# A hybrid of convolution, attention and experts: 64 by 32 tiles, and the residual in the centre tap

## The diff under test

Pieces 1 to 3 no longer use the float32 `centring` matmul. With xn = (x - mean)/deviation per group, x = deviation * xn + mean; so the centre tap of these pieces becomes `conv_centred + centring * deviation`, made anew for each image by VectorE, split into two float16 parts (one more pair of matmuls a piece), and the centred mean is added as VectorE empties the bank. Variances, keys and values are made in tiles of 64 rows and 32 columns, one row half (`j`) at a time. The padded image is laid with even and odd columns apart, so that the moving columns are contiguous; keys lie in order, so that a score block reads 128 contiguous ones; 3136 keys take the place of 3200 columns. Almost all places in `AT` are new.

```diff
-        keys, values_t = sb("keys", [P, GROUP_KEYS]), sb("values_t", [P, GROUP_KEYS])
+        keys, values_t = sb("keys", [P, 2, T]), sb("values_t", [P, KB * U])
-MW = -(-KEYS // MC // 2) * 2
+MW = S // MC
...
+    "taps": (-2.1187,),
-    "var": (-1.4424, -1.2529),
+    "var_k": (-1.2034, -1.1956),
+    "var_v": (-1.1609, -1.1608),
-    "key": (-1.2380, -1.2215),
+    "key": (-1.1816, -1.1803),
-    "value": (-1.1165, -1.0222),
+    "value": (-1.1233, -1.0657),
...
+        def column(shift):
+            first = shift % 2 * (PADW // 2) + shift // 2
+            return slice(first, first + QUADS)
...
+                        elif kind == "taps":
...
+                            v.scalar_tensor_tensor(tap_whole[:], centring[:], deviation[:, par:par + 1], conv_centred[:, TAPS // 2, :], ALU.mult, ALU.add).then_inc(tap_chain, 1)
+                            dve.wait_ge(tap_chain, 2 * n + 1)
+                            v.tensor_copy(centre_tap[:, par, 0, :], tap_whole[:]).then_inc(tap_chain, 1)
+                            dve.wait_ge(tap_chain, 2 * n + 2)
+                            v.tensor_tensor(centre_tap[:, par, 1, :], tap_whole[:], centre_tap[:, par, 0, :], ALU.subtract).then_inc(taps_ready, 1)
...
-                                v.tensor_copy(piece(xn, p), c_bank[:, 0:T]).then_inc(residual_ready, 1)
+                                v.tensor_scalar(piece(xn, p), c_bank[:, 0:T], centred_mean[:, par:par + 1], None, ALU.add).then_inc(residual_ready, 1)
...
-                            parts_of = key_parts[:].rearrange("p a (i b) -> p a i b", i=U)
-                            v.tensor_tensor(parts_of[:, 1], keys[:].rearrange("p (b i) -> p i b", i=U), parts_of[:, 0], ALU.subtract).then_inc(key_low_ready, 1)
+                            v.tensor_tensor(key_parts[:, 1, j, :], keys[:, j, :], key_parts[:, 0, j, :], ALU.subtract).then_inc(key_low_ready, 1)
...
+                def by_pieces(bank, j, weights, tile):
+                    for p in range(PIECES):
+                        done = mm(bank[p * U:(p + 1) * U, 0:T], weights, piece(tile, p)[j * C:(j + 1) * C, :], start=True, stop=True)
+                    return done
+
+                def by_quarters(bank, j, weights, tile):
+                    rows = slice(j * C, (j + 1) * C)
+                    mm(bank[j * U:(j + 1) * U, VW:VW + U], weights, tile[rows, KFULL * P:HALF], start=True, stop=True)
+                    for q in (*range(j + 1, GROUP), *range(j + 1)):
+                        done = mm(bank[q * U:(q + 1) * U, 0:VW].rearrange("u (b i) -> u b i", i=U), weights, by_quarter(tile, rows)[:, q], start=True, stop=True)
+                    return done
...
+                            row = [(conv_centred if p else conv_st)[:, dy * 3 + dx, :] for dx in range(3)]
+                            shifts = [0, 1, 2]
+                            if p and dy == 1:
+                                row[1:2] = [centre_tap[:, par, 0, :], centre_tap[:, par, 1, :]]
+                                shifts = [0, 1, 1, 2]
+                            for dx, weights in zip(shifts, row):
                                 for j in range(2):
...
-                                done = mm(into, weights[:, dy * 3 + dx, :], chunks[:, :, dy:dy + CR, j + dx:j + dx + HW - 1:2],
-                                              start=dy + dx == 0, stop=p == 0 and dy + dx == 4)
+                                    done = mm(into, weights, chunks[:, :, dy:dy + CR, column(j + dx)], start=dy + dx == 0, stop=dy + dx == 4)
...
-                                        done = mm(c_bank[j * C:(j + 1) * C, 0:T], centring[:, j * C:(j + 1) * C], piece(xr[:, par, :], p), start=False, stop=True)
...
-                            for r in range(2):
-                                done = mm(bank[r * C:(r + 1) * C, 0:T], var_block[:].rearrange("p j u -> p (j u)"), sq[:, r, :], start=True, stop=True)
+                            pe.wait_ge(sq_ready, PIECES * (n + 1))
+                            (by_pieces if kind == "var_k" else by_quarters)(bank, j, block[rows, j * C:j * C + U], sq).then_inc(x_filled[use.bank], 1)
...
-                                done = mm(into[:, 0:T], ks[par][0:KS + 2, k:KEYS:KB], queries, start=True, stop=True)
+                                done = mm(into[:, 0:T], ks[par][0:KS + 2, key_at(k):key_at(k) + P], queries, start=True, stop=True)
```

More of the change, by code:

```diff
@@ L30 @@
 QCOLS = (QB + 1) * P
[L31 to L34, removed]
+KFULL = HALF // P
+KREST = HALF - KFULL * P
+KB = 2 * KFULL + 1
+REST_ROWS = 2 * KREST
+VW = KFULL * U
 MC = 7
-MW = -(-KEYS // MC // 2) * 2
+MW = S // MC
 GROUP = P // U
@@ L98 @@
[L98 to L121, removed]
+    "load": (-3.6867,),
+    "stats": (-3.4682, -3.4027, -3.2665, -3.1939),
+    "moments": (-3.1391,),
+    "pair": (-3.0783,),
@@ new lines @@
+    "root": (-3.0370,),
+    "taps": (-2.1187,),
+    "shift": (-2.9691,),
+    "norm": (-2.9296, -2.8132),
+    "mask": (-2.7969, -2.6450),
+    "high": (-2.7977, -2.7650),
+    "low": (-2.5638, -2.5491),
+    "part_move": (-2.3612,),
+    "conv": (-2.1222, -2.0981, -2.0809, -1.9930, -1.9723, -1.9565, -1.8354, -1.8232, -1.8231, -1.7594, -1.7576, -1.7519),
+    "residual": (-2.0606, -1.9319, -1.8114, -1.7497),
+    "mean": (-1.7885,),
+    "centre": (-1.7909,),
+    "square": (-1.7452, -1.6884, -1.6475, -1.4900),
@@ new lines @@
+    "var_own": (-1.7194,),
+    "var_k": (-1.2034, -1.1956),
+    "var_v": (-1.1609, -1.1608),
+    "rstd_own": (-1.6775,),
+    "rstd_k": (-1.2469, -1.1872),
+    "rstd_v": (-1.0701, -1.0223),
+    "own": (-1.3759,),
+    "base": (-1.0649,),
+    "query": (-1.2064,),
+    "query_high": (-1.2827,),
+    "query_low": (-1.3208,),
+    "key": (-1.1816, -1.1803),
+    "key_scale": (-1.2283, -1.1939),
+    "key_high": (-1.1623, -1.1607),
+    "key_low": (-1.1134, -1.0894),
+    "key_move": (-0.7828,),
@@ new lines @@
+    "max_rest": (-0.6410,),
+    "top_rest": (-0.7028,),
+    "max_turn": (-0.4074,),
+    "top_turn": (-0.6527,),
+    "row_max": (-0.4854,),
+    "row_part": (-0.2841,),
+    "row_rest": (-0.1848,),
+    "row": (-0.2210,),
+    "score": (0.0143, 0.0177, 0.0653, 0.0949, 0.1581, 0.2043, 0.2217, 0.2233, 0.2472, 0.2580, 0.2969, 0.3499, 0.3997, 0.4304, 0.4379, 0.5470,
+         0.5744, 0.6002, 0.6491, 0.6813, 0.7235, 0.7566, 0.7581, 0.7962, 0.8052),
+    "exp": (0.0282, 0.0569, 0.1126, 0.1322, 0.2133, 0.2338, 0.2499, 0.2846, 0.3121, 0.3124, 0.3291, 0.3803, 0.3866, 0.3938, 0.4090, 0.4112,
+         0.4348, 0.4419, 0.4424, 0.4612, 0.4807, 0.6018, 0.6931, 0.8527, 0.8644),
@@ L122 @@
+    "sum": (0.5365, 0.5880, 0.6490, 0.6888, 0.9362),
+    "fold": (1.0464,),
+    "attend": (0.4340, 0.5868, 0.6680, 0.7579, 0.8147, 0.9233, 0.9532),
+    "gather": (0.9454,),
+    "project": (1.1134,),
+    "divide": (1.1740,),
+    "mean2": (1.2175,),
+    "centre2": (1.1751,),
+    "square2": (1.5769,),
+    "var2": (1.7871,),
+    "rstd2": (1.6477,),
+    "apply2": (1.8356,),
 }
@@ L183, in attention_phase @@
         steps, uses = plan(images)
-        block, pair = sb("block", [P, P]), sb("pair", [P, P])
+        block, pair = sb("block", [P, P]), sb("pair", [P, 2, P])
         mask = sb("mask", [P, CHUNKS, 2])
@@ L272, in group_of, with block_rows, key_at, by_quarter @@
             return probs[:, held(n, g):held(n, g) + GROUP, :].rearrange("p k n -> p (k n)")
+        def column(shift):
+            first = shift % 2 * (PADW // 2) + shift // 2
+            return slice(first, first + QUADS)
+        def block_rows(k):
+            return slice(0, P if k < KB - 1 else REST_ROWS)
+        def key_at(k):
+            return k // KFULL * HALF + k % KFULL * P
+        def by_quarter(tile, rows):
+            return tile[rows, 0:KFULL * P].rearrange("p (b q i) -> p q b i", q=GROUP, i=U)
         def wait_bank(engine, use):
@@ L440, in run @@
                             v.tensor_copy(gm[:], x_bank[use.bank][:, 0:1]).then_inc(stat_chain, 1)
+                            v.tensor_copy(centred_mean[:, par:par + 1], x_bank[use.bank][:, 2:3]).then_inc(means_saved, 1)
                             dve.wait_ge(stat_chain, n * LINKS + PIECES + 2)
@@ L475, in run @@
                         elif kind == "key_scale":
-                            h, = a
+                            j, = a
                             use = uses["key", n, a]
                             wait_bank(dve, use)
[L479 to L483, removed]
@@ L484, in run @@
-                            v.tensor_tensor(keys[:, h * T:(h + 1) * T], x_bank[use.bank][:, 0:T], rstd[:, h, :], ALU.mult).then_inc(x_freed[use.bank], 1)
+                            dve.wait_ge(rstd_k_ready, 2 * n + j + 1)
+                            wait(dve, key_low_ready, 2 * n + j - 1)
+                            v.tensor_tensor(keys[:, j, :], x_bank[use.bank][:, 0:T], rstd_k[:, j, :], ALU.mult).then_inc(x_freed[use.bank], 1)
                         elif kind == "key_low":
-                            dve.wait_ge(key_high_ready, n + 1)
@@ L489, in run @@
```

(101 more changed lines are left out.)

128 lines of the change are left out of this document (50 added, 78 removed).

## The program it belongs to

```python
x = x + conv3x3(group_norm(x, 32 groups), sign(weight))      # x: 32 images, 64 channels, 56 x 56
t = tokens(x)                                                # 3136 tokens of 64 per image
t = t + attention(ln(t))       # one head of 32: softmax(Q K^T / sqrt(32)) V W_o + b_o + ln(t)
t = t + experts(ln(t))         # 8 dense experts 64-64-64-64 with batch norm, softmax gate on the image mean
# ln: over the 64 channels, no weights
```

## Where the time went without the edit

| what | before |
|---|---|
| time, median of 3 | 1357.24 us (lowest 1357.07) |
| profiled execution, its own time | 1357.12 us |
| span of its slowest core | 1355.3 us |
| PE busy | 1256.4 us, 93%, 9722 matmul instructions |
| DVE, ACT, POOL busy | 1023.9, 841.3, 875.0 us (76, 62, 65%) |
| window 900 to 940 us: PE, DVE, ACT, POOL busy | 39.74, 34.37, 28.39, 32.10 of 40 us |
| granted TensorE clock in that window | 1.00 of full speed |

### Its profile

How to read it: one execution, slowest core, us unless ns; L and a number is a source line. 1 busy time by engine, 2 the same in 40 slices (tenths; PEclk the granted TensorE clock), 3 DMA queues, 4 the chain that set the end, 5 groups by cost and what they waited for, 6 DMA issues and landing times. The chain is left out here.

```text
span 1355.3 us, 26584 instructions; the slowest of 8 cores (1349.8 to 1355.3 us)
## 1 busy us (share of the span) xinstructions
PE 1256.4 (93%) x9722; PEld 573.4 (42%) x9722; DVE 1023.9 (76%) x2003; ACT 841.3 (62%) x1659; POOL 875.0 (65%) x515
## 2 busy tenths in 40 slices
PE   2689999999999999999999999999999997569998
PEld 1334444444444444444444444444444443134443
DVE  5376888888888888888888888888888776316665
ACT  3337676767676767676767676767676754225554
POOL 5127777777777777777777777777777766540000
PEclk9888999999999999999999999999999998569999
DMA  5643333333333333333333343333333210010000
GB/s 144 129 133 105 117 117 118 117 118 118 116 118 117 119 116 120 115 120 115 120 115 121 112 123 116 119 116 119 116 115 116 63 43 20 0 25 25 25 25 25
DMA packets 56777, 133.21 MB, mean 98 GB/s; under 512 B 20088, under 2 KB 35848, under 8 KB 56648
## 3 DMA queue, kind: packets, MB, share of 16 engines
q1 hardware_dynamic: 56648, 131.50, 33.2%
HBM read 80.87 MB, written 16.33 MB: 72 GB/s over the span
## 5 line engine op out<-in xcount | busy, mean ns | idle before, releaser
L721 ACT ACTIVATE probs<-bank 128x392 f32<-128x392 f32 x768 | 350.4, 492 | 233.5 <-PE bank L847 225.4
L389 POOL TENSOR_TENSOR sums<-sums,probs 128x1568 f32<-128x1568 f32 x128 | 467.3, 3651 | 38.7 <-ACT probs L721 29.2
L519 DVE TENSOR_REDUCE part_max<-bank 128x1 f32<-128x458 f32 (+1 forms) x672 | 379.4, 623 | 69.0 <-PE bank L827 66.1
L847 PE MATMUL bank<-qs,ks 98*128 98x392 f16 x768 | 257.5, 368 | 10.2 <-ACT probs L721 4.2
L827 PE MATMUL bank<-ks,qs 96*128 96x458 f16 (+1 forms) x672 | 196.5, 361 | 1.9 <-DVE part_max L519 1.9
L787 PE MATMUL bank<-parts,conv_centred 128*64 128x392 f16 x1728 | 195.1, 352 | 1.6 <-DVE xn L459 1.6
L357 POOL TENSOR_TENSOR xh<-xh,mask 128x112 f32<-128x112 f32 x128 | 45.1, 373 | 223.2 <-ACT xh L651 223.2
L847 PEld LDWEIGHTS bank<-qs,ks 98*128 98x128 f16 x768 | 104.5, 151 | 189.7 <-ACT probs L721 99.9
L862 PE MATMUL bank<-probs,vs 128*32 128x392 f32 x1536 | 150.2, 509 | 0.1
L365 POOL TENSOR_TENSOR low<-xh,high 128x1008 f16<-128x1008 f32 x64 | 132.4, 2093 | 7.4 <-ACT high L658 7.4
L1095 ACT ACTIVATE h<-l_bank,parameters 128x392 f32<-128x392 f32 x128 | 79.7, 673 | 76.3 <-PE l_bank L1156 76.3
(11 more groups left out here) (174 smaller groups left out, 1880.8 us busy)
## 6 DMA issues: line engine op xcount, KB each, us to landing
xh<-in_x_halo_dram SPq DMA_DIRECT2D x32, 1008.0 KB, 8.1
xr<-in_x_own_dram SPq DMA_DIRECT2D x32, 784.0 KB, 6.5
ks<-key_dram SPq DMA_DIRECT2D x96, 200.0 KB, 3.5
parts<-high SPq DMA_DIRECT2D x64, 261.0 KB, 3.9
parts<-low SPq DMA_DIRECT2D x64, 261.0 KB, 5.0
key_dram<-key_parts SPq DMA_DIRECT2D x32, 400.0 KB, 2.4
qs<-row_parts SPq DMA_DIRECT2D x256, 0.2 KB
out_dram<-fin SPq DMA_DIRECT2D x16, 196.0 KB, 1.9
```

The costliest lines, as they stand in the source:

```text
L389: gp.tensor_tensor(sums[:, par, :], sums[:, par, :], group_of(n, g), ALU.add).then_inc(sum_done, 1)
L519: v.tensor_reduce(part_max[:, b, m:m + 1], x_bank[use.bank][:, 0:min(MW, KEYS - m * MW)], AX.X, ALU.max).then_inc(x_freed[use.bank], 1)
L721: s.activation(probs_of(n, k), s_bank[g % SB][:, 0:T], ACT.Exp, scale=scale).then_inc(p_ready, 1)
L847: done = mm(into[:, 0:T], ks[par][0:KS + 2, k:KEYS:KB], queries, start=True, stop=True)
```

## Timing with the edit

Run time went up by 4.8%.

The changed kernel takes 1423.09 us (median; 1419.31 the lowest) beside 1357.15 us before: ratio 1.048, interval 1.045 to 1.051. It is slower by 66 us, where 69 us less were forecast. In some executions of these kernels one die runs at a lower clock and takes longer; ratios and differences compare the others.

A forecast was written before the change was run, and what follows sets the result against it. TensorE was taken to bind the stage of overlapped images. Terms of -1.7 - 0.4 - 0.2 = -2.3 us per image, over 29 to 32 images about -69 us, gave 1288 us, between 1258 and 1325.

The forecast's parts named there:

- TensorE binds, so what leaves its queue leaves the time: Long stage of 32 overlapped images: TensorE busy almost without a gap, other engines some 15% or more free.
- VectorE gets the tap preparation, but loses a strided subtraction; neither is on the path: VectorE's work in the image pipeline: tap preparation added, a strided subtraction removed, neither on the path; no time given.
- The terms for TensorE: Per image: -1.7 us centring, -0.4 variances, keys and values after waits, -0.2 smaller items.
- forecast -1.7: Convolution: three float32 centring passes removed (2.3 us), three float16 tap pairs added (0.55 us); net -1.7 us per image.
- -0.8, which is what was expected ahead of waits: Variances, keys and values as 64 by 32 tiles: -0.8 us an image, perhaps half lost to waits.
- The rival that was named for a slower kernel: Row halves don't overlap (+1.4 us), crowded banks stall TensorE another 1 us an image: about 1378 us; chance of slower 0.04.
- 2.3 us an image, of which only 0.4 was set aside for waits: Image pipeline's summed gain: -2.3 us per image, with half of the tiles' -0.8 us taken as lost to waits.

The follow-up runs named there:

- the control: Kernel before with GpSimd's last sum of each image cut from 1568 to 392 columns: 1359.20 us in its one execution, 1359.29 without the cut.
- the residual first: Changed kernel with only the first residual's place on VectorE moved ahead of the tap instructions and key parts: 1475.22 us.

## Afterwards

### Why the prediction was wrong

**Main cause.** The change put short VectorE instructions (a float32 to float16 cast and others with two inputs in SBUF) into a slot in which GpSimd runs a sum of 3.5 us. Such an instruction waits until the sum has ended: the cast took 3.41 us in the median and 0.19 at least. The key parts and the image's first residual, which empties the convolution's bank, stand behind it in VectorE's order, and TensorE cannot go on with the convolution: it stood 2.6 us an image, and its granted clock in mid-pipeline fell from 1.00 to 0.96. With GpSimd's last sum cut to a quarter of its columns the changed kernel took 1330.2 us instead of 1423.1. Up to the start of the expert stage this is 95 us less, while the same cut gave the kernel before, which has a smaller wait of the same kind, 12 us. The change thus added 83 us that hang on that sum, with the lower clock counted in, more than the 66 us of the loss; with the short sum in both kernels it gains 17 us, a little over 1%.

**"TensorE binds, so what leaves its queue leaves the time": held only up to the first new gap.** TensorE's busy time in 600 us fell from 592.6 to 538.0, and the pipeline's period, from one image to the next, rose from 33.8 to 35.6 us. Idle shares of 15% or more on the other engines were taken as slack. A share says nothing of where in the period the idle time lies, or whether an instruction may run there.

**"VectorE gets the tap preparation, but loses a strided subtraction; neither is on the path": this is the step that failed.** The tap preparation is three short VectorE instructions an image that make the new centre tap. It was not priced from a row at all. At its unhindered length it is 0.7 us; in its slot it was 3.9 us, in front of the one VectorE instruction that TensorE needs next. The trace of the kernel before had the sign: `mv`, one element a partition, took 0.22 us at least and 0.85 at most, and `t`, 128 by 196 with two inputs in SBUF, 0.42 at least and 0.96 in the median. At 881.07 us `mv` waits in its 0.85 us for the sum that runs from 878.36 to 881.90. Where the mean of a small instruction is far above its minimum, look beside it for what holds it.

**The cast is not special, and neither is the changed order.** With the taps made where GpSimd idles, the cast took 0.20 us and the key parts took over the wait (1444.5 us). With an instruction of two inputs in the cast's place, that one took 3.44 us (1433.4 us). With one unused cast added to the kernel before, in an otherwise unchanged order, 111 us were lost. Holding the sum back until the residual was made freed the slot, but made the fold late, which reads that sum, and gave back only 19 us.

**The terms for TensorE were nearly right.** In the changed kernel with the short sum, a piece of ten tap pairs took 1.92 us where nine pairs and a centring pass had taken 1.64 + 0.76: -1.4 us an image, forecast -1.7. Variances, keys, values and the rest of the attention took 0.83 + 2.61 + 0.83 = 4.27 us instead of 5.11: -0.8, which is what was expected ahead of waits, so the row halves did overlap. (The forecast's terms were 4.3 us for all three before, then 0.7 for the variances, 0.7 for the keys and 1.4 for the values. That gives -0.8 only if the variances count twice; the changed kernel does make them twice, once in the layout of the keys and once in that of the values.) The rival that was named for a slower kernel, with the halves one after the other and the crowded banks, was not what happened.

**What was over-counted even so: 2.3 us an image, of which only 0.4 was set aside for waits.** With the short sum in both kernels TensorE's busy time an image falls from 33.4 to 30.9 us, but the period only from 33.5 to 32.7. The rest has become gaps: from 400 to 1000 us TensorE stands for 33 us instead of 2, among them 10.2 for the fold, 8.5 for the residual of a later piece, 7.5 for an exponential and 4.3 for a transfer into the queries' tile. So even without the main cause the forecast gain of 69 us would have been about 17. The residual moved to the centre tap alone, in the old order and with its cast at 0.20 us, gave 1372.6 us, 0.9% slower. It seems that TensorE was bound to so little more than VectorE that 1.4 us less of its work met waits for VectorE; how the loss of that variant divides among VectorE's new instructions was not tried.

### What to carry to other kernels

Before adding a short VectorE instruction beside long GpSimd ones, look up which engine runs what in that slot, and price the instruction at the GpSimd instruction's length if it is a copy, a cast or has two inputs in SBUF. Compare each small instruction's minimum with its mean and its maximum: the difference can be a wait that stands in no list of waits. When one engine has no gap and two others are at 80% with their orders fixed, work taken from the first is worth little until the next instruction it waits for has been named. When a control's total time stands still, look at all its cores and at the start of the next stage: here two cores lost elsewhere what the control had gained.

### What the runs showed of the hardware

- VectorE's instructions with two inputs in SBUF, and its float32 to float16 cast in SBUF, do not get done while a GpSimd tensor_tensor that began before them runs: the cast took 3.42 us beside a sum of 3.53, 0.72 beside one of 0.84, 0.20 beside none. One that began at 930.04 us, before the sum's start at 930.19, took its usual 0.28 us. The Trainium skill's page "SBUF — State Buffer", section "Who interferes with whom", states this as an exclusive lock on a shared pair of ports, held for the whole instruction by whichever comes first; the trace agrees.
- It holds for one element a partition too: `gb` took 1.50 us instead of 0.13. An instruction with one of its inputs in PSUM is spared: in the changed kernel the scaling of the values at 944.69 us took 0.55 us while GpSimd worked from 943.11 to 947.14.
- It goes both ways: in the kernel before, GpSimd's `base`, 0.6 us elsewhere, took 1.76 us at 876.63 beside VectorE's key parts (876.32, 1.65 us).
- The granted clock fell only where TensorE had long gaps. From 400 to 1000 us it is 1.00, the level of 2.4 GHz, with waits of at most 0.6 us (kernel before) and of at most 1.0 us (changed kernel with the short sum, 33 us idle in all). It is 0.96 with waits of up to 2.9 us (changed kernel, 62 us idle in all) and 0.95 with waits of up to 1.9 us (sum held back, 49 us). The idle time alone doesn't give it: with the residual first it is 0.91 at 63 us.
- Eight matmuls of 64 by 32 in two banks (16 instructions, all row and column tiles) took 0.83 us, about one 128 by 128 float32 matmul of the same length (0.66 to 0.76 us).
